# Layer 1 attention: the next pair's K and Q projections move from the maxima's slots into the weighing

**Profile.** How to read it: one execution, slowest core, us unless ns; L and a number is a source line. 1 busy time by engine, 2 the same in 40 slices (tenths; PEclk the granted TensorE clock), 3 DMA queues, 4 the chain that set the end, 5 groups by cost and what they waited for, 6 DMA issues and landing times. The chain is left out here.

```text
span 5194.2 us, 76752 instructions
## 1 busy us (share of the span) xinstructions
PE 4816.2 (93%) x26379; PEld 1885.8 (36%) x26379; DVE 4058.9 (78%) x4857; ACT 3363.0 (65%) x6637; POOL 1967.3 (38%) x1522
## 2 busy tenths in 40 slices
PE   8949999999999999999994799999998699999997
PEld 5624454545444454545442122222223222222222
DVE  7657767676776767677866799999994699999996
ACT  3325665656666666666652388888884388888886
POOL 0017878787887878787881100000000100000000
PEclk9979999999999999999996799999998699999998
DMA  1034333342423333342200311111110211111110
GB/s 37 5 119 123 76 99 96 87 120 53 125 57 96 88 105 100 73 125 50 57 15 19 83 29 29 29 29 30 29 23 2 79 29 29 32 32 29 29 23 6
DMA packets 171390, 298.23 MB, mean 57 GB/s; under 512 B 39060, under 2 KB 108576, under 8 KB 167392
## 3 DMA queue, kind: packets, MB, share of 16 engines
q1 hardware_dynamic: 169420, 292.95, 22.1%
q10 hardware_dynamic: 1584, 0.37, 0.0%
HBM read 187.39 MB, written 101.25 MB: 56 GB/s over the span
## 5 line engine op out<-in xcount | busy, mean ns | idle before, releaser
L1943 ACT ACTIVATE a_prob<-ps 128x512 f32<-128x512 f32 (+1 forms) x3264 | 1699.8, 601 | 288.3 <-PE ps L1823 283.4
L2001 DVE TENSOR_REDUCE a_mx<-ps 128x1 f32<-128x1024 f32 x1536 | 1815.2, 1220 | 70.5 <-PE ps L1835 54.8
L1370 POOL TENSOR_TENSOR tot_p<-tot_p,prob 128x512 f32<-128x512 f32 (+1 forms) x922 | 1300.8, 1411 | 351.0 <-ACT prob L1182 263.9
L1835 PE MATMUL ps<-a_K,a_Q 59*128 59x512 bf16 (+1 forms) x3328 | 1094.6, 386 | 56.1 <-DMA a_Q<-q_stack_dram 44.2
L1182 ACT ACTIVATE prob<-ps 128x512 f32<-128x512 f32 (+1 forms) x1512 | 800.8, 607 | 511.2 <-PE ps L1030 510.3
L1823 PE MATMUL ps<-a_Q,a_K 59*128 59x512 bf16 (+1 forms) x3264 | 988.7, 383 | 55.6 <-ACT a_prob L1943 49.4
L1859 PE MATMUL ps<-a_prob,a_V 128*9 128x512 f32 x6528 | 872.1, 596 | 10.9 <-ACT a_acc L1927 10.9
L1029 PE MATMUL ps<-QA,KA 128*128 128x512 f32 (+1 forms) x1888 | 841.5, 446 | 0.0
L1041 PE MATMUL ps<-prob,V 128*64 128x512 f32 x3024 | 801.1, 599 | 0.7 <-ACT prob L1182 0.7
L1030 PE MATMUL ps<-QB,KB 128*128 128x512 f32 (+1 forms) x1888 | 746.3, 395 | 0.0
L1278 DVE TENSOR_TENSOR tot_d<-tot_d,prob 128x512 f32<-128x512 f32 x539 | 616.3, 1143 | 145.9 <-ACT prob L1182 128.7
(11 more groups left out here) (439 smaller groups left out, 4363.4 us busy)
## 6 DMA issues: line engine op xcount, KB each, us to landing
a_K<-k_stack_dram SPq DMA_DIRECT2D x128, 300.2 KB
k_hi_dram<-hi_s SPq DMA_DIRECT2D x112, 256.0 KB, 2.1
k_lo_dram<-lo_s SPq DMA_DIRECT2D x112, 256.0 KB, 2.4
KA<-k_hi_dram SPq DMA_DIRECT2D x64, 384.0 KB, 4.3
KA<-k_lo_dram SPq DMA_DIRECT2D x64, 384.0 KB, 5.6
KB<-k_hi_dram SPq DMA_DIRECT2D x64, 384.0 KB, 6.7
k_bf_dram<-bf_s SPq DMA_DIRECT2D x112, 128.0 KB, 1.8
KM<-k_bf_dram SPq DMA_DIRECT2D x32, 448.0 KB, 5.6
```

The costliest lines, as they stand in the source:

```text
L1370: nc.gpsimd.tensor_tensor(tot_p[0:r, u % 2, :], tot_p[0:r, u % 2, :], p, ALU.add).then_inc(totalled_p, 1)
L1835: last = nc.tensor.matmul(c.banks(slot(step) + half)[:, 0:k], Q[u % 3][MROW:MROW + ROWS, j * P:(j + 1) * P], K[(u // HALVES) % 2][MROW:MRO ...
L1943: nc.scalar.activation(prob[0:r, batch % 2, t % BATCH, :], c.banks(n % 3)[0:r, :], ACT.Exp, scale=SCALE).then_inc(exped, 1)
L2001: nc.vector.tensor_reduce(mx[:, u % 2, j, i % FULL:i % FULL + 1], c.banks(slot(step), 2), AX.X, ALU.max).then_inc(maxed, 1)
```

**Old kernel.**

| what | value |
|---|---|
| median of 3 runs | 5195.4 us (5192.53 to 5197.79) |
| profiled execution, its own time | 5195.9 us |
| its span | 5194.2 us |
| TensorE busy | 4816.2 us, 93% |
| VectorE busy | 4058.9 us, 78% |
| ScalarE busy | 3363.0 us, 65% |
| GpSimd busy | 1967.3 us, 38% |
| granted TensorE clock, mean | 0.957 of full |
| layer 1's units, by the turning of the first and the last maximum | 403.7 to 2668.7 us for 31 units |

**Computes.**

```python
xn = (x - mu) * rsqrt(var + EPS) * ln_g + ln_b
q = split_heads(xn @ Wq)
k, v = split_heads((xn @ Wkv)[..., :INNER]), split_heads((xn @ Wkv)[..., INNER:])
mem = split_heads(memories @ Wm)          # memories = ctx_1024
k, v = concatenate([k, mem], axis=2), concatenate([v, mem], axis=2)
attn = softmax(einsum('bhid,bhjd->bhij', q, k) * 64 ** -0.5, axis=-1)
return merge_heads(einsum('bhij,bhjd->bhid', attn, v)) @ Wo + bo
```

**Patch.** Before, a projection took one of the two maxima's slots and stood behind the fourth or sixth score tile of its round. Now it stands in the weighing that ends the round, behind the second and the fourth of its eight tiles, and takes the next bank of the scores' ring. Rounding, cutting and casting follow at the end of the round on their engines. The rounding now counts into `exped`, the cut into a new `lo_out`, and the next user of that bank waits for both. The first pair's projections, ahead of the units, stay as they were.

```diff
-    EXTRAS_BEHIND = (3, 5)
+    EXTRAS_BEHIND, KEYS_BEHIND = (3, 5), (1, 3)
...
+    def keys_of(u, r):
+        p, i = divmod(u, 4)
+        if p + 1 < PAIRS and i < 2 and 2 <= r < 7:
+            return [(p + 1) * JOBS + k for k in range(9 * i + 2 * (r - 2), min(9 * i + 2 * (r - 1), 9 + 8 * i))]
+        return []
...
+                def ring_bank(n):
+                    if n >= 3:
+                        pe.wait_ge(exped, n - 2)
+                        if n - 3 in key_at:
+                            pe.wait_ge(lo_out, key_at[n - 3] - JOBS + 1)
+                    return c.banks(n % 3)
+
+                def project_key(k):
+                    p, (kind, src, a, n, _) = k // JOBS, jobs[k % JOBS]
+                    bank = ring_bank(key_no(k))
+                    pe.wait_ge(weights_in[p % 2], 64 * ((p + 1) // 2))
+                    nc.tensor.matmul(bank[:, 0:n], weights[p % 2][:, kind, :], src[:, a:a + n], start=True, stop=True
+                                     ).then_inc(scored, 1)
...
-                def weigh(u, tiles):
+                def weigh(u, tiles, keys=()):
...
-                    for t in tiles:
+                    keys = dict(zip(KEYS_BEHIND, keys))
+                    for n, t in enumerate(tiles):
                         g = t % 2
                         last = nc.tensor.matmul(c.banks(ACC)[DH * g:DH * (g + 1), :],
                                                 V[:, t, DH * side:DH * (side + 1)], prob_of(u, t), start=(t < 2),
                                                 stop=(t + 2 >= TILES), skip_group_check=True)
-                    last.then_inc(weighed, 1)
+                        if n == len(tiles) - 1:
+                            last.then_inc(weighed, 1)
+                        if n in keys:
+                            project_key(keys[n])
...
-                            weigh(*weighed_in(u, r))
+                            weigh(*weighed_in(u, r), keys_of(u, r))
```

ScalarE, VectorE and GpSimd take their part behind the second pair of maxima steps of the round:

```diff
                         for step in max_steps(u, r, 1):
                             lift(*step)
+                        for k in keys_of(u, r):
+                            round_hi(k)
...
                         for step in max_steps(u, r, 1):
                             maximum(*step)
+                        for k in keys_of(u, r):
+                            cut_lo(k)
...
                         for what in extras:
                             take_extra(*what)
+                        for k in keys_of(u, r):
+                            cast(k)
```

More of the change, by code:

```diff
@@ L706, in extras_of @@
             found += [("v", (p, g)) for g in ((GROUPS - 3, GROUPS - 2), (GROUPS - 1,))[r]]
[L707 to L711, removed]
-        return found
+        if p + 1 < PAIRS and i == 3 and r >= 2:
+            found += [("v", (p + 1, 2 * (r - 2) + n)) for n in range(2)]
+        return found
+    def keys_of(u, r):
[3 more added lines that the diff above has]
+        return []
     def max_steps(u, r, part):
@@ L750, in before_slot, with takes_ring, key_no @@
         return n - 4 if n < WIDE_SLOTS else n - 2
+    ring, key_at = {}, {}
+    def takes_ring(kind, u, t):
+        if kind == "key":
+            key_at[len(ring)] = t
+        ring[kind, u, t] = len(ring)
+    takes_ring("nm", 0, 0)
+    for u in range(UNITS):
+        for r in range(ROUNDS):
+            for v, t in scored_in(u, r):
+                takes_ring("score", v, t)
+            if r == NM_AT and u + 1 < UNITS:
+                takes_ring("nm", u + 1, 0)
+            for k in keys_of(u, r):
+                takes_ring("key", 0, k)
+    takes_ring("score", UNITS - 1, TILES - 1)
     def ring_no(u, t):
-        return 1 + (TILES + 1) * u + t + (1 if t == TILES - 1 and u + 1 < UNITS else 0)
+        return ring["score", u, t]
     def nm_no(u):
-        return 0 if u == 0 else 1 + (TILES + 1) * (u - 1) + TILES - 1
+        return ring["nm", u, 0]
+    def key_no(k):
+        return ring["key", 0, k]
     raised = [(j, s) for s in range(LIFTED) for j in range(UQ)]
@@ L859, in l1_attention @@
         with phase(nc, "chain", "scored", "exped", "weighed", "slotted", "released", "v_out", "hi_out", "cast_out",
-                   "totalled_d", "totalled_p", "nm_ready", "acc_out", "fin_out", "rec_ready", "added", "y_clear", "lifted", "rest_ready", "var_ready", "std_ready", "h_ready", "hT_ready", "stored_0", "stored_1", "stored_2",
+                   "totalled_d", "totalled_p", "nm_ready", "acc_out", "fin_out", "rec_ready", "added", "y_clear", "lifted", "rest_ready", "lo_out", "var_ready", "std_ready", "h_ready", "hT_ready", "stored_0", "stored_1", "stored_2",
                    "weights_in_0", "weights_in_1", "wo_in_0", "wo_in_1", "max_in_0", "max_in_1", "q_in_0", "q_in_1",
@@ L863, in l1_attention @@
                 block, chain, scored, exped, weighed, slotted, released, v_out, hi_out, cast_out, totalled_d,
-                totalled_p, nm_ready, acc_out, fin_out, rec_ready, added, y_clear, lifted, rest_ready, var_ready, std_ready, h_ready, hT_ready, stored_0, stored_1, stored_2, weights_in_0, weights_in_1, wo_in_0,
+                totalled_p, nm_ready, acc_out, fin_out, rec_ready, added, y_clear, lifted, rest_ready, lo_out, var_ready, std_ready, h_ready, hT_ready, stored_0, stored_1, stored_2, weights_in_0, weights_in_1, wo_in_0,
                 wo_in_1, max_in_0, max_in_1, q_in_0, q_in_1, seg_in_0, seg_in_1, seg_in_2, seg_in_3, seg_in_4):
@@ L889, in store @@
                     done = stored[k % DEPTH]
-                    sp.wait_ge(hi_out, k + 1)
+                    if k < JOBS:
+                        sp.wait_ge(hi_out, k + 1)
+                    else:
+                        sp.wait_ge(exped, key_no(k) + 1)
                     for to, frm, m in parts:
@@ L894, in store @@
                         sp.wait_ge(v_out, freed[slot_no["k", k]][1])
+                    elif k >= JOBS:
+                        sp.wait_ge(lo_out, k - JOBS + 1)
                     else:
@@ L955, in _ @@
                     for r in range(ROUNDS):
-                        for kind, what in extras_of(u, r):
-                            if kind == "k":
-                                store(what)
                         for v, t in scored_in(u, r):
@@ L961, in _ @@
                                 load_segment(v // HALVES + 1, t // SEG)
+                        for k in keys_of(u, r):
+                            store(k)
                     if u + 2 < UNITS:
@@ L980, in project @@
                     bank = take_slot(slot_no["k", k])
-                    if p >= 1:
-                        pe.wait_ge(weights_in[p % 2], 64 * ((p + 1) // 2))
                     nc.tensor.matmul(c.banks(bank)[:, 0:n], weights[p % 2][:, kind, :], src[:, a:a + n],
@@ L1013, in turn_nm @@
                     pe.wait_ge(nm_ready, u + 1)
-                    if n >= 3:
-                        pe.wait_ge(exped, n - 2)
-                    nc.tensor.matmul(c.banks(n % 3)[0:UQ, 0:P], nm[:, u % 2, :], c.ident[:], start=True, stop=True
+                    nc.tensor.matmul(ring_bank(n)[0:UQ, 0:P], nm[:, u % 2, :], c.ident[:], start=True, stop=True
                                      ).then_inc(scored, 1)
@@ L1025, in score @@
                         pe.wait_ge(seg_in[t // SEG], 48 * (h + 1))
-                    if n >= 3:
-                        pe.wait_ge(exped, n - 2)
-                    out, cols = c.banks(n % 3)[0:r, :], slice(t * P, t * P + r)
+                    out, cols = ring_bank(n)[0:r, :], slice(t * P, t * P + r)
                     nc.tensor.matmul(out, KA[:, cols], QA[u % 2][:], start=True, stop=False)
                     nc.tensor.matmul(out, KB[:, cols], QB[u % 2][:], start=False, stop=True).then_inc(scored, 1)
-                def weigh(u, tiles):
+                def weigh(u, tiles, keys=()):
                     pe.wait_ge(exped, ring_no(u, tiles[-1]) + 1)
@@ L1061, in extra @@
                 def extra(kind, what):
-                    if kind == "k":
-                        project(what)
-                    elif kind == "v":
+                    if kind == "v":
                         project_v(*what)
@@ L1117, in round_hi @@
                 def round_hi(k):
-                    n = slot_no["k", k]
-                    act.wait_ge(slotted, n + 1)
+                    if k < JOBS:
+                        n = slot_no["k", k]
+                        bank, done = c.banks(slot(n)), hi_out
+                        act.wait_ge(slotted, n + 1)
+                    else:
+                        n = key_no(k)
+                        bank, done = c.banks(n % 3), exped
+                        act.wait_ge(scored, n + 1)
                     if k >= DEPTH:
@@ L1124, in round_hi @@
                     m = jobs[k % JOBS][3]
-                    nc.scalar.copy(hi_s[k % DEPTH][:, 0:m], c.banks(slot(n))[:, 0:m]).then_inc(hi_out, 1)
+                    nc.scalar.copy(hi_s[k % DEPTH][:, 0:m], bank[:, 0:m]).then_inc(done, 1)
                 def take_v(p, g):
```

(26 more changed lines are left out.)

**After the run.** The kernel now needs 0.52% more time.

The changed kernel took 5221.9 us (median; 5217.0 to 5224.0), the one before 5194.0 us beside it: a ratio of 1.0052, 95% interval 1.0034 to 1.0069. It is slower by 28 us.

A forecast was written before the change was run, and what follows sets the result against it. TensorE was taken to bound the stage: 5195 us plus 39 for tiling switches minus 10 given back made 5224, lowered to 5220 us because some switching may hide; range 5200 to 5236 us.

The forecast's parts named there:

- TensorE bounds the stage: Layer 1 units: TensorE busy 73.19 of 73.90 us where projections run, 66.70 of 66.70 us where none do.
- VectorE would do the same work: Whole stage: ScalarE and VectorE do the same work, in stretches where they have slack; no time was added for it.
- The price of a switch: Weighing: one excursion between 128x64 column pairs and a 128x128 tile costs 0.33 us, one per projection, 119 x 0.33 = 39 us.
- a part of it might hide behind waits that are there anyway: Projections in the weighing: some of the excursion may hide behind existing waits, so 5220 us was named instead of 5224.
- What the move gives back: Old place among the scores: 0.7 us beyond the columns for 8 projections, some 10 us for all 119, mostly slot waits.
- The columns of these eight projections: Layer 1 unit with eight projections: their own columns need 6.5 us of the 7.2 us by which they lengthen it.
- The way to the other side: Weighing: projection weights load while it streams, the excursion is free, slot waits vanish: 5185 us; faster by over 0.2%: 0.16.

**Why the prediction of a slower kernel was right, and which term was off.**

The main cause: each projection in the weighing makes TensorE leave the weighing's pairs of 128x64 tiles for a full 128x128 tile and come back, and that round trip takes about 0.35 us beyond the passes themselves, 119 times. The same kernel with the projections cut into two 64-column tiles side by side, at the same place and in the same banks, took 5180.6 us instead of 5221.9: 41.3 us, or 0.35 us for each projection. The kernel went from 5194.0 to 5221.9 us because this is more than the 15 us that the move gives back without the switches (5195.5 to 5180.6).

- That TensorE bounds the stage held. After the change the profile lists it as busy for 75.90 of 75.90 us in a unit with eight projections, the switches included, and a unit without projections kept its 66.7 us.
- That VectorE would do the same work held for the number of its instructions, not for their time: it was busy 99 us longer. The time does not show it, as in the kernel at 5180.6 us, where VectorE is as slow, TensorE waits for it 3.4 us in layer 1, all of it for maxima, as it did in the kernel before.
- The price of a switch was read from the last unit, where scores and weighing meet with no maxima between: 0.33 us there and back. The runs gave 0.35 us (the projections cut into 64-column tiles), 0.36 (both projections of a round at one stop, 19.9 us for 56 stops less) and 0.34 in single rounds. 119 x 0.33 = 39 us was forecast, 41.3 were measured.
- That a part of it might hide behind waits that are there anyway did not hold in the new place: the 0.34 us of a single round come to 40 us for 119, and the tile shape was worth 41.3, so nothing was hidden there, and the 4 us taken off for it had no ground. In the old place a part did hide: the kernel before with only its projections cut into 64-column tiles got slower by 32 us, not by 40, and the 11.7 us that TensorE had waited there for the cut were gone from its trace.
- What the move gives back was set too low. The forecast was 10 us, from 0.7 us for the eight projections of one unit; measured without the switches it is 5195.5 - 5180.6 = 15 us. The columns of these eight projections were put at 6.5 us, but with 64-column tiles such a unit is only 73.0 - 66.7 = 6.3 us longer than one without projections, so it gained 73.9 - 73.0 = 0.9. The other unit of the pair, with nine projections, was taken at the rate of the first and gained 78.3 - 77.2 = 1.1. Seven pairs make 14 us of the two. TensorE's wait for the remainder's cut, 49 times and 11.7 us in the kernel before and none in the changed one, can account for most of it; what the rest is stays open.
- That the number came so near is in part luck, as the errors nearly cancelled: the switches cost 2 us more than forecast, the move gave back 5 us more, and 4 us were taken off that did not hide. So the 5220 us that were named stand 2 us under the 5221.9 measured.
- The way to the other side was a projection whose weights load while the weighing streams, at 5185 us. That did not happen: in the changed kernel the projection's load starts at 1097.82 us, together with its matmul. With 64-column tiles it starts at 1085.91 us, 0.43 us ahead of its matmul, and the kernel takes 5180.6 us. But there no switch is left at all, so whether a load ahead of time would alone make a switch free is not shown.

The Trainium skill (TensorEngine Tiling (Array Packing), Key Properties) states that changing the tiling mode, not only the tile, drains TensorE. The traces here agree: the starts show 0.09 us lost ahead of the projection and 0.25 from it back into the weighing, its weights are not loaded ahead, and with one tile shape through the weighing both effects are gone.

The rival explanation was that the weighing, cut in pieces, or the ring's banks, held for a projection, cost the time. It fails on three counts: the changed kernel's trace shows no wait of TensorE on the ring, the tile shape alone turned 28 us more than before into 15 us less, and moving both projections of a round to one stop in the same weighing saved 20 us.

**What to carry to other kernels.**

Before a matmul is moved to a stretch that runs in another tile shape, count the shape's changes and price them from a place in the trace where the two shapes already meet: here that gave 0.33 us there and back, and 0.35 us were measured, on an engine that has no slack. If the move is worth making, give the moved matmul the shape of its new neighbours: as two 64-column tiles side by side it streams the same columns in the same time, and the move's 15 us come out as a gain. Where that can't be done, gather such matmuls at one stop: two projections at one stop cost 0.35 us together, and one alone as much.

**What was unexpected.**

VectorE's adds of `tot_d` became slower with the new place, and no wait of TensorE came of it. The largest group of them on the page of the changed kernel (busy us, mean ns, then idle time before them):

```profile
L1327 DVE TENSOR_TENSOR tot_d<-tot_d,prob 128x512 f32<-128x512 f32 x539 | 695.8, 1291 | 155.0 <-ACT prob L1226 127.9
```

In the kernel before:

```profile
L1278 DVE TENSOR_TENSOR tot_d<-tot_d,prob 128x512 f32<-128x512 f32 x539 | 616.3, 1143 | 145.9 <-ACT prob L1182 128.7
```

The mean went from 1143 to 1291 ns. It is 1289 ns in the kernel with 64-column tiles in the weighing and 1138 in the one with 64-column tiles in the old place. So it follows the place, not the switches. VectorE is 99 us busier (4158.3 against 4058.9), 80 us of it in this group, and the kernel with 64-column tiles in the weighing, at 5180.6 us, carries it as well. Why the adds slow down stays open.
